# Third node stage of a graph network: row statistics from an accumulated sum and squares about the mean

**Profile.** One profiled execution on the slowest core, in us unless ns is written; L12 is line 12 of the kernel. 1 busy time (PEld: TensorE's weight loads), 2 busy tenths in 40 slices (PEclk: granted clock), 3 DMA queues, 4 the chain that ended last, 5 costly groups with the idle time before them and its releaser, 6 DMA issues. The chain is left out here.

```text
span 9265.2 us, 103097 instructions
## 1 busy us (share of the span) xinstructions
PE 4703.1 (51%) x18908; PEld 3413.0 (37%) x18908; DVE 6235.8 (67%) x20125; ACT 3260.7 (35%) x8442; POOL 5207.7 (56%) x5121
## 2 busy tenths in 40 slices
PE   8856100006999433335772111100077877799944
PEld 4422000005888211114552111100055555588833
DVE  7888433337888798998886666679944444455577
ACT  5422000335777111115771000024422222244499
POOL 7866666665555566665555666656677777400000
PEclk9998655558999555558996555555578888899955
DMA  0299788888998444447994333368845555566699
GB/s 20 93 302 301 253 277 273 276 275 278 302 303 296 140 147 144 146 146 242 323 324 138 105 104 105 107 181 269 265 84 84 84 84 84 109 203 203 201 326 346
DMA packets 1143017, 1839.82 MB, mean 199 GB/s; under 512 B 218094, under 2 KB 564898, under 8 KB 1142374
## 3 DMA queue, kind: packets, MB, share of 16 engines
q1 hardware_dynamic: 637094, 927.78, 29.8%
q0 software_dynamic: 257536, 587.44, 25.2%
q10 hardware_dynamic: 247744, 318.00, 10.0%
HBM read 1044.55 MB, written 788.03 MB: 198 GB/s over the span
## 5 line engine op out<-in xcount | busy, mean ns | idle before, releaser
L703 POOL DMA_INDIRECT st<-S,last_i x1176 | 1232.7, 1048 | 869.3 <-issue 468.2
L925 POOL DMA_INDIRECT rows<-T,src_i x784 | 743.4, 948 | 259.3 <-issue 247.7
L642 ACT ACTIVATE xo<-z,shift,rsd 128x256 f32<-128x256 f32 x1568 | 854.7, 597 | 2.0 <-issue 2.0
L938 PE MATMUL psE<-encs,attr 4*128 4x256 f32 x784 | 405.2, 668 | 755.8 <-issue 384.3
L952 ACT ACTIVATE psX<-diff 128x32 f32<-128x32 f32 x392 | 78.8, 201 | 1945.7 <-DVE diff L1000 1000.4
L1135 POOL DMA_INDIRECT A<-comb,ai x392 | 629.2, 1605 | 158.8 <-issue 141.3
L938 PE MATMUL psE<-fes,attr 64*128 64x8 f32 x784 | 199.6, 363 | 981.6 <-DMA attr<-in_attr64T 676.1
L477 DVE SCALAR_TENSOR_TENSOR sums<-sums,same,rows 128x256 f32<-128x256 f32 x784 | 381.3, 486 | 443.6 <-issue 190.0
L1207 DVE TENSOR_SCALAR eq<-psI,src_f 128x128 f32<-128x128 f32 x392 | 136.8, 349 | 666.8 <-DMA A<-comb,ai 610.0
L543 PE MATMUL psC<-sums,chain 128*128 128x256 f32 x4 | 2.4, 698 | 1145.8 <-PEq L417 1145.8
L1149 PE MATMUL psH<-rbf,wf1s 20*128 20x256 f32 x784 | 263.5, 462 | 606.5 <-DMA rbf<-in_rbfT 606.5
(11 more groups left out here) (233 smaller groups left out, 15755.0 us busy)
## 6 DMA issues: line engine op xcount, KB each, us to landing
X<-xo ACTq DMA_DIRECT2D x588, 256.0 KB
xt<-X SPq DMA_DIRECT2D x588, 256.0 KB
S<-sums SPq DMA_DIRECT2D x392, 272.0 KB
A<-zero SPq DMA_DIRECT2D x392, 256.0 KB
S<-sums SPq DMA_DIRECT2D x392, 256.0 KB
xt<-in_x SPq DMA_DIRECT2D x392, 256.0 KB
T<-tt ACTq DMA_DIRECT2D x196, 280.0 KB
T<-tt ACTq DMA_DIRECT2D x196, 272.0 KB
```

The source lines that it names most:

```text
L642: ins = e.activation(y[s][:, k, :], z[s][:, k, :], ACT.Identity, bias=shift[s][:, k, :], scale=rsd[s][:, k, :])
L703: e.indirect_dma_start(st[s][:, k, :], None, sums_table, bass.IndirectOffsetOnAxis(ap=last_i[:, c:c + 1], axis=0))\
L925: e.indirect_dma_start(rows[s][:, k, :], None, table, bass.IndirectOffsetOnAxis(ap=src_i[:, c:c + 1], axis=0))\
L938: mm = e.matmul(psE[s % 2][:, k * EW:(k + 1) * EW], attr[s][:, k, :], weights[:], start=True, stop=True)
```

**Starting point.**

| what | value |
|---|---|
| time, median of 3 runs | 9277.06 us (9252.37 to 9278.6) |
| the profiled execution | 9266.91 us, span 9265.2 us |
| busy over the span: VectorE, GpSimd, TensorE, ScalarE | 67%, 56%, 51%, 35% |
| third node stage: first and last weighted message (L756) | 6135.2 and 6718.1 us |
| mean rate of the DMA engines over the span | 199 GB/s |

**Task.**

```python
def _layernorm(x, axis=-1, eps=1e-05):
    m = jnp.mean(x, axis=axis, keepdims=True)
    v = jnp.var(x, axis=axis, keepdims=True)
    return (x - m) / jnp.sqrt(v + eps)
...
    rst = jax.ops.segment_sum(msg, dst, num_segments=N)
    rst = rst + bias[None, :, :]
    return rst.reshape(N, H * D)
...
    x = _layernorm(x + _L2_gnn_ref(x, edge_attr_64, src, dst, ...), axis=-1)
```

**Modification.** In the third node stage alone, `norm_of` gives way to a new helper `spread_of`. The last addition is made for each column by an instruction that also accumulates the row's sum; VectorE scales that to minus the mean; ScalarE squares about the mean into PSUM and accumulates the squares; the root takes the sum of squares scaled by 1/256. The first two node stages and the last stage keep `norm_of`. The order of VectorE's steps in the third stage is written anew.

```diff
+        def spread_of(ctx, NS, G, z, y):
+            t = lambda n: [ctx.enter_context(sbuf(f"{n}{s}", [P, G, 1], F32)) for s in range(NS)]
+            total_z, minus_mean, squares, sd, rsd, shift = t("total_z"), t("minus_mean"), t("squares"), t("sd"), t("rsd"), t("shift")
+            psQ = ctx.enter_context(psum("psQ", [P, G * D], F32))
+            centered, squared, rooted, recip, inverted = (stage_of(n, NS) for n in ("centered", "squared", "rooted", "recip", "inverted"))
+            def add(e, i, s, more, xb, summed):
+                for k in range(G):
+                    ins = e.scalar_tensor_tensor(z[s][:, k, :], more[:, k, :], 1.0, xb[s][:, k, :], ALU.mult, ALU.add,
+                                                 accum_out=total_z[s][:, k, :])
+                ins.then_inc(signal(summed, s), 1)
+            def center(e, i, s, summed):
+                hold(e, *done(summed, i, s))
+                e.tensor_scalar(minus_mean[s][:], total_z[s][:], -1.0 / D, None, ALU.mult).then_inc(signal(centered, s), 1)
+            def square(e, i, s):
+                hold(e, *done(centered, i, s))
+                for k in range(G):
+                    ins = e.activation(psQ[:, k * D:(k + 1) * D], z[s][:, k, :], ACT.Square, bias=minus_mean[s][:, k, :],
+                                       accum_out=squares[s][:, k, :])
+                ins.then_inc(signal(squared, s), 1)
+            def root(e, i, s):
+                hold(e, *done(squared, i, s))
+                e.activation(sd[s][:], squares[s][:], ACT.Sqrt, bias=epsc[:], scale=1.0 / D).then_inc(signal(rooted, s), 1)
+            def invert(e, i, s):
+                hold(e, *done(rooted, i, s))
+                e.reciprocal(rsd[s][:], sd[s][:]).then_inc(signal(recip, s), 1)
+            def shift_by(e, i, s):
+                hold(e, *done(recip, i, s))
+                e.tensor_tensor(shift[s][:], minus_mean[s][:], rsd[s][:], ALU.mult).then_inc(signal(inverted, s), 1)
...
-                            e.tensor_tensor(z[s][:], more, xb[s][:], ALU.add).then_inc(signal(st_["summed"], s), 1)
+                            if table:
+                                e.tensor_tensor(z[s][:], more, xb[s][:], ALU.add).then_inc(signal(st_["summed"], s), 1)
+                            else:
+                                sp_add(e, i, s, more, xb, st_["summed"])
+                        if not table:
+                            unrolled(R, NS, [(combine, 0), (add_bias, 0), (add, ADD), (lambda i, s: sp_invert(e, i, s), APPLY), (invert_weights, 0),
+                                             (lambda i, s: sp_center(e, i, s, st_["summed"]), ADD), (lambda i, s: sp_shift(e, i, s), APPLY), (mix, 0)])
+                            return
...
-                        stages += [(lambda i, s: ln_root(e, i, s), ADD), (apply, APPLY), (store, APPLY + 1)]
+                        if table:
+                            stages += [(lambda i, s: ln_root(e, i, s), ADD)]
+                        else:
+                            stages += [(lambda i, s: sp_square(e, i, s), ADD), (lambda i, s: sp_root(e, i, s), ADD)]
+                        stages += [(apply, APPLY), (store, APPLY + 1)]
```

More of the change, by code:

```diff
@@ L645, in norm_of, with apply @@
             return ln_stats, ln_measure, ln_root, ln_invert, ln_shift, ln_apply
+        def spread_of(ctx, NS, G, z, y):
[26 more added lines that the diff above has]
+                e.tensor_tensor(shift[s][:], minus_mean[s][:], rsd[s][:], ALU.mult).then_inc(signal(inverted, s), 1)
+            def apply(e, i, s, finished):
+                hold(e, *done(inverted, i, s))
+                for k in range(G):
+                    ins = e.activation(y[s][:, k, :], z[s][:, k, :], ACT.Identity, bias=shift[s][:, k, :], scale=rsd[s][:, k, :])
+                ins.then_inc(signal(finished, s), 1)
+            return add, center, square, root, invert, shift_by, apply
@@ L680, in layer_nodes @@
                 TURNX, TABLE = APPLY + 1, APPLY + 2
-                ln_stats, ln_measure, ln_root, ln_invert, ln_shift, ln_apply = norm_of(ctx, NS, G, z, xo)
+                if table:
+                    ln_stats, ln_measure, ln_root, ln_invert, ln_shift, ln_apply = norm_of(ctx, NS, G, z, xo)
+                else:
+                    sp_add, sp_center, sp_square, sp_root, sp_invert, sp_shift, ln_apply = spread_of(ctx, NS, G, z, xo)
                 with nc.Block() as block:
```

**Predicted.** In the third node stage the bound was to pass from VectorE, 2.94 us a pair, to ScalarE and GpSimd, about 2.67. Saving 0.27 us times 190 pairs, about 50 us: 9277 - 50 = 9227 us, between 9190 and 9264.

**After the run.** About level: a run takes 0.29% more time than it did.

The changed kernel takes 9299.28 us (median of 16 runs, 9278.85 to 9313.13) where the kernel before takes 9271.25 us (17 runs). The ratio is 1.0029, with a 95% interval of 1.0021 to 1.0036: 0.3% slower, where 0.5% faster was forecast. The profiled execution took 9311.26 us, with a span of 9309.5 us.

The account below looks back on a forecast made before the run.

Parts of the forecast that it names:

- VectorE sets this pace.: Third node stage before the change: VectorE, busy 98.20 us of 100, sets the pace of 2.94 us a pair.
- GpSimd is a floor beneath: 2.5 us a pair.: Third node stage: GpSimd's gather of 0.94 us and gap of 0.30, twice, allow no pair under 2.5 us.
- The price of VectorE's and ScalarE's new work.: Third node stage after the change: VectorE takes 2.45 to 2.62 us a pair, ScalarE 2.5 to 2.7.
- Some of a quicker pace will be lost to transfers.: Third node stage: with the DMA share at 0.89 and 274 GB/s, transfers take part of the gain; no separate size.
- The way to the other side.: Third node stage: ScalarE's square chain 1.0 us a pair beyond the last stage's pace, kernel 9345 us; slower: one in eleven.

**Why the prediction was wrong.**

**The measured outcome and its cause.** The kernel became 0.3% slower, 9299.28 against 9271.25 us, since beside two gathers a pair the third node stage doesn't keep the quicker pace that the change gives VectorE: it took 3.12 us a pair of columns where it had taken 2.99. With two gathers a pair it stayed at 3.08 to 3.12 us in every variant of the changed kernel. With the change and both gathers replaced by plain loads of the same bytes the stage took 2.40 us a pair and the kernel 9141.69 us against 9248.28; with one of the two replaced it took 2.41 us and 9166.04 against 9274.32. The 0.5 us that the change takes from VectorE is real, but it shows only where the gathers are fewer. What the gathers do is seen in the trace's semaphore records: signals that VectorE and ScalarE give at the end of an instruction are recorded late, and the engines stand until then. Of the signals recorded in this stage, 158 of 962 came more than 1 us after the instruction's end in the changed kernel (up to 4.4 us) and 24 of 571 in the kernel before; without gathers none of 2068, and with one gather a pair none of 1370, came more than 0.03 us after it. With gathers about half of the signals have no record, so the counts are samples.

**"VectorE sets this pace."** Half right. In the kernel before it was busy 98 us of 100, with one gather in 1.49 us (392 gathers from 6128.0 to 6709.3 us). But late signals were there already (24 of 571 by over 1 us), so that there was next to nothing to gain. A busy share of 98% says that an engine can't do more; it doesn't say that the next limit is far.

**"GpSimd is a floor beneath: 2.5 us a pair."** This is the step that failed: in its place the stage with two gathers a pair measured 3.08 to 3.12 us. The prediction added the duration of a gather, 0.94 us, and the shortest gap behind it, 0.30 us, twice. That is the pace within a burst (325 of the 391 steps from one gather to the next are at it in the changed kernel), not a pace that a whole stage held. The trace of the kernel before has the average pace of three other stages, from the first and last starts of their gathers:

```profile
L583 POOL DMA_INDIRECT st<-S,last_i x392: 943/949/1226, 1006.8 to 1566.6; - x196
```

```profile
L445 POOL DMA_INDIRECT rows<-in_x,src_i x392: 943/947/1202, 390.5 to 984.2; - x196
L445 POOL DMA_INDIRECT rows<-T,src_i x392: 943/949/1193, 1575.3 to 2128.4; - x196
```

559.8, 593.7 and 553.1 us for 391 steps are 1.43, 1.52 and 1.41 us a gather. No stage did better, though the first has VectorE busy only 31% of the time and no ScalarE work. Two gathers at these paces are 2.83 to 3.04 us a pair, and had the prediction put this range in place of 2.5, the sum would have given little or no gain: 2.99 us was what the stage already took. It isn't shown that gathers set the pace there (in the stage of 1.52 us GpSimd waited 75 us for VectorE's sums), so this range is a warning and no measured limit. Nor did the prediction have a term for late signals at all.

**The price of VectorE's and ScalarE's new work.** Somewhat too high, on the safe side. The forecast was 2.45 to 2.62 us for VectorE and 2.5 to 2.7 for ScalarE. With the gathers away the stage ran at 2.40 us, VectorE busy 99.5% and ScalarE 94.7% of the time, so neither needs more than that. For VectorE the two accumulating additions were priced too high: with their readouts they took 0.73 us from the first start to the next instruction (6399.08 to 6399.81 in the changed kernel), where the one addition before took 0.60 by the same reading, 0.13 us more and not 0.20 to 0.37. For ScalarE a square into PSUM took 0.46 us where an activation into SBUF took 0.59, and the readout of its accumulator took 0.19 us.

**"Some of a quicker pace will be lost to transfers."** Not what happened. The bytes weren't the limit at 3.1 us a pair: 336 GB/s flowed in this stage without gathers, and leaving out a sixth of the bytes with gathers in place changed next to nothing (3.08 us a pair, at 218 GB/s). They may be the next one: a DMA share of 0.89 at 2.94 us a pair is 2.6 us of transfers a pair, an estimate from the kernel before, and without gathers, at 2.40 us, the share was 1.00.

**The way to the other side.** The forecast named a square chain on ScalarE that costs far more. It doesn't: that chain kept 2.40 us a pair. The kernel got slower in another way. Before, VectorE went at an even 2.9 us a pair, and the two gathers of a pair came 1.25 and about 1.65 us after the one before. With quicker engines GpSimd gathers in bursts 1.25 us apart, 35 of 58 of them of eight gathers (all four sets of buffers), then VectorE stands, mostly for 2 to 3.5 us, and the average comes to 3.12 us a pair instead of 2.99: 25 us over the stage. The chance of one in eleven that the forecast gave to slower rested on the dear square chain, so it was not earned by this. That VectorE's load doesn't set the 3.1 us was shown by giving it 0.3 us more work a pair: 9310.15 against 9278.74 us, and still 3.10 us a pair. Another order of its steps (9272.45 against 9248.28) and the accumulated sum put into PSUM (9273.83 against 9242.79) left it at 3.10 us too.

**What stays open.** Shown is that the stalls and the late signals go when one or both gathers of a pair go. When VectorE's own pace asks for a gather in 1.33 us (padded to 2.66 us a pair), they come in number; at one in 1.45 they are few; at one in 2.40 there are none. Density alone isn't shown to be enough: in two earlier stages of the kernel before (1007 to 1567 and 1575 to 2128 us) up to 14 and 16 gathers followed each other at 1.25 us, with VectorE busy 31% and 34% of the time, and all 157 recorded signals of the engines (of 774) came within 0.01 us; in the stage from 390 to 984 us, with TensorE and ScalarE at work and VectorE busy 81%, 57 of 415 came over 1 us late. So it may take dense gathers and busy engines with many signals together. Not shown is what in the gathers' path holds the signals back, and why the average in bursts is worse than the even pace. The kernels with plain loads also read the rows in order instead of at chosen places, and from SyncE's queue instead of GpSimd's; gathers of rows in order weren't tried, nor a gather held back by GpSimd so that the changed kernel would keep 1.45 us between gathers.

**What to carry to other kernels.**

Check the floor of an engine that isn't full against the pace that it kept over a whole stage, (last start - first start) / (count - 1), and don't take it from one duration and the shortest gap: here 1.41 to 1.52 us against 1.25 us a gather. Relieving an engine at 98% is worth only the distance to the next limit, and a replacement of the suspected second limit by something harmless (here gathers by plain loads of the same size) measures that distance before anything is tuned. Where bursts make engines wait, the slower but even engine can be the better one: here 2.99 against 3.12 us a pair. And when an engine stands though its inputs are ready, look at when the signals were recorded, not only at what its instructions wait for.

**What the runs showed of the hardware.**

In the stalls it is the engines' signals that come late, not their work. A stall of the changed kernel with its accumulated sum put into PSUM shows it in the trace's semaphore records:

| signal of VectorE | instruction ended, us | signal recorded, us |
|---|---|---|
| the sum (readout of its accumulator) | 6194.27 | 6195.76 |
| the root's reciprocal | 6194.33 | 6196.46 |
| the weights' reciprocal | 6194.45 | 6197.17 |
| the scaled sum | 6195.94 | 6197.89 |

The records come in the order in which the signals were given, 0.71, 0.71 and 0.72 us apart, and the scaling, the shift and the weighted message, which wait for the first three, began 0.02 us after them. In the last stage, which has no gathers and moves 355 GB/s, all 813 signals of TensorE, VectorE and ScalarE between 8950 and 9150 us were recorded within 0.02 us of the instruction's end. In the third node stage with both gathers replaced by plain loads of the same bytes, at 336 GB/s, all 2068 were within 0.03 us, and so were the 1370 recorded ones with one gather of two replaced. So neither busy engines nor the rate of the transfers delays signals by itself; with two gathers a pair beside the same engines, 158 of 962 were over 1 us late. What holds them back isn't shown.

A tiny scaling with source and destination in SBUF can be held until a gather ends (five cases above 200 ns between 6239 and 6255 us in the changed kernel), and the kernel before with one such operation added shows the same spread: up to 376 ns into SBUF, at most 119 ns into PSUM. By the Trainium skill, page "SBUF — State Buffer", section "Who interferes with whom", VectorE and GpSimd share a pair of SBUF ports by an exclusive lock, and tensor_scalar can enter a mode that needs it. The traces agree, with the times just given. By the same section the one that waits is blocked for the whole instruction of the other. Here that came to about 0.1 us a pair on average (256 ns a scaling against 152 with the sum in PSUM), and taking it away didn't move the time.
